# The message half of a gate, computed in the aggregation and carried in the gathered rows

## What was changed

The gate's weights for the message become one column, `gate_col` (128 x 1), made in the set-up. In `aggregate`, after the four blocks of running sums are turned back, TensorE multiplies the same four blocks by this column into `psA` (128 x 4), and ScalarE copies the result into a 129th column of the rows that go to `run_tab`; to make room in PSUM, `psV` goes from two buffers to one. In `combine` the gather fetches 129 values a row, VectorE's two reductions are gone, and ScalarE's exponential, one per block now, reads the message half from the gathered row and takes the skip half, with its sign turned in the set-up, as its bias.

```diff
...
@@ -493,15 +494,18 @@
                 fused = psD[:, P:P + DC * C].rearrange("p (c o) -> p c o", c=DC)
                 nc.vector.memset(fused_s[:, :, GW:], 0.0)
                 nc.vector.tensor_copy(fused_s[:, :, 1:GW], fused).then_inc(gates, 1)
-                nc.vector.tensor_tensor(skip_gate[:], wbeta[:, 1, :], wbeta[:, 2, :], ALU.subtract).then_inc(gates, 1)
+                nc.vector.tensor_tensor(skip_gate[:], wbeta[:, 2, :], wbeta[:, 1, :], ALU.subtract).then_inc(gates, 1)
                 nc.vector.tensor_copy(K.b_skip[:, 1:GW], K.b_kvqs[:, 3 * C:4 * C]).then_inc(gates, 1)
-                nc.vector.tensor_tensor(K.gate_w[:, 0:C], wbeta[:, 0, :], wbeta[:, 2, :], ALU.add)
-                nc.vector.memset(K.gate_w[:, C:GW], 1.0)
+                nc.vector.tensor_tensor(gate_row[:], wbeta[:, 0, :], wbeta[:, 2, :], ALU.add).then_inc(col_parts, 1)
+                dve.wait_ge(col_parts, 1)
+                nc.vector.tensor_tensor(gate_diag[:], gate_row[:], K.ident[:], ALU.mult).then_inc(col_parts, 1)
                 dve.wait_ge(gates, 3)
                 for c in range(DC):
                     nc.vector.tensor_tensor(gate_prod[:, c, :], fused_s[:, c, 1:GW], skip_gate[:], ALU.mult
                                             ).then_inc(gates, 1)
                 nc.vector.tensor_tensor(gate_prod[:, DC, :], K.b_skip[:, 1:GW], skip_gate[:], ALU.mult).then_inc(gates, 1)
+                dve.wait_ge(col_parts, 2)
+                nc.vector.tensor_reduce(K.gate_col[:], gate_diag[:], AX_X, ALU.add)
                 dve.wait_ge(gates, 4 + DC)
                 nc.vector.tensor_reduce(gate_sum[:], gate_prod[:], AX_X, ALU.add).then_inc(gates, 1)
                 dve.wait_ge(gates, 5 + DC)
@@ -1364,11 +1368,12 @@
         vT = [t.sb(f"ag_vT{s}", [P, U]) for s in range(2)]
         msg = [t.sb(f"ag_msg{s}", [P, U]) for s in range(2)]
         run = [t.sb(f"ag_run{s}", [P, U]) for s in range(4)]
-        rows = [t.sb(f"ag_rows{s}", [P, T, C]) for s in range(4)]
+        rows = [t.sb(f"ag_rows{s}", [P, T, GW]) for s in range(4)]
         pos = [t.sb(f"ag_pos{s}", [P, T], I32) for s in range(4)]
         number = [t.sb(f"ag_number{s}", [P, T, LINE], I32) for s in range(4)]
         number_clear = t.sem("ag_number_clear")
-        psV = [t.psum(f"ag_psV{s}", [P, U]) for s in range(2)]
+        psV = t.psum("ag_psV", [P, U])
+        psA = t.psum("ag_psA", [P, T])
         psW = [t.psum(f"ag_psW{s}", [P, U]) for s in range(2)]
         psG = [t.psum(f"ag_psG{s}", [P, U]) for s in range(2)]
         psR = [t.psum(f"ag_psR{s}", [P, T, C]) for s in range(2)]
@@ -1377,6 +1382,7 @@
             "ag_v_turned", "ag_v_copied", "ag_w_spread", "ag_msg_done", "ag_run_done", "ag_run_turned",
             "ag_rows_done", "ag_pos_done")
         pos_out, wg_zero = K.aggregate_pos_out, t.sem("ag_wg_zero")
+        gate_turned, gate_copied = t.sems("ag_gate_turned", "ag_gate_copied")
 
         with nc.Block() as block:
             @block.sync
@@ -1402,6 +1408,7 @@
                     done = st.back(4)
                     if done.valid():
                         done.wait(sp, rows_done)
+                        done.wait(sp, gate_copied)
                         if done.last():
                             done.back(1).wait_dma(sp, rows_out)
                         sp.dma_start(unit_rows(K.run_tab, done).rearrange("(p t) d -> p t d", t=T),
@@ -1415,9 +1422,9 @@
                 def body(st):
                     if st.valid():
                         st.wait_dma(pe, vj_in)
-                        st.wait_free(pe, v_copied)
+                        st.wait_free(pe, v_copied, slots=1)
                         for n in range(T):
-                            mm = nc.tensor.transpose(psV[st.s][:, n * P:(n + 1) * P], vj[st.slot(4)][:, n, :], K.ident[:])
+                            mm = nc.tensor.transpose(psV[:, n * P:(n + 1) * P], vj[st.slot(4)][:, n, :], K.ident[:])
                         mm.then_inc(v_turned, 1)
                     late = st.back(3)
                     if late.valid():
@@ -1427,6 +1434,11 @@
                             mm = nc.tensor.transpose(psR[late.s][:, n, :], run[late.slot(4)][:].rearrange("c (p t) -> c t p", t=T)[:, n, :],
                                                      K.ident[:])
                         mm.then_inc(run_turned, 1)
+                        late.wait_free(pe, gate_copied, slots=1)
+                        for n in range(T):
+                            mm = nc.tensor.matmul(psA[:, n:n + 1], run[late.slot(4)][:].rearrange("c (p t) -> c t p", t=T)[:, n, :],
+                                                  K.gate_col[:], start=True, stop=True)
+                        mm.then_inc(gate_turned, 1)
                     if st.valid():
                         st.wait_dma(pe, wg_in)
                         st.wait_free(pe, run_done)
@@ -1442,12 +1454,14 @@
                         st.wait(act, v_turned)
                         st.wait_free(act, msg_done)
                         nc.scalar.copy(vT[st.s][:].rearrange("c (p t) -> c t p", t=T),
-                                       psV[st.s][:].rearrange("c (t p) -> c t p", t=T)).then_inc(v_copied, 1)
+                                       psV[:].rearrange("c (t p) -> c t p", t=T)).then_inc(v_copied, 1)
                     late = st.back(3)
                     if late.valid():
                         late.wait(act, run_turned)
                         late.wait_dma_free(act, rows_out)
-                        nc.scalar.copy(rows[late.slot(4)][:], psR[late.s][:]).then_inc(rows_done, 1)
+                        nc.scalar.copy(rows[late.slot(4)][:, :, 0:C], psR[late.s][:]).then_inc(rows_done, 1)
+                        late.wait(act, gate_turned)
+                        nc.scalar.copy(rows[late.slot(4)][:, :, C], psA[:]).then_inc(gate_copied, 1)
                 sweep(act, NU, 4, 3, body, cycle=4)
 
             @block.vector
@@ -1467,7 +1481,7 @@
                     mid = st.back(1)
                     if mid.valid():
                         mid.wait(dve, msg_done)
-                        mid.wait_free(dve, run_turned, slots=4)
+                        mid.wait_free(dve, gate_turned, slots=4)
                         if mid.static and mid.j == 0:
                             first = 0.0
                         else:
@@ -1516,13 +1530,13 @@
             return [Split(t, f"cb_{name}{s}", shape) for s in range(2)]
 
         xt = [t.sb(f"cb_x{s}", [P, HT, D]) for s in range(8)]
-        ax = [t.sb(f"cb_ax{s}", [P, HT, C + GW]) for s in range(8)]
+        ax = [t.sb(f"cb_ax{s}", [P, HT, 2 * GW]) for s in range(8)]
         mr, xn = two("mr", [P, HT * 2]), two("xn", [P, HT, D])
         xnT, qnT, xmT = [two_split(n, [P, DC, HT * P]) for n in ("xnT", "qnT", "xmT")]
         qnF = two("qnF", [P, DC, HT * P])
         ex, pk, qn = two("ex", [P, HT, D]), two("pk", [P, HT, D]), two("qn", [P, HT, D])
         nrm, rn = two("nrm", [P, HT, MH]), two("rn", [P, HT, MH])
-        gp, gs, ge, beta = two("gp", [P, HT, GW]), two("gs", [P, HT]), two("ge", [P, HT]), two("beta", [P, HT])
+        ge, beta = two("ge", [P, HT]), two("beta", [P, HT])
         dif, o = two("dif", [P, HT, C]), two("o", [P, HT, C])
         oT = two_split("oT", [P, HT * P])
         x1 = [t.sb(f"cb_x1{s}", [P, HT, D]) for s in range(4)]
@@ -1541,7 +1555,7 @@
         x_in, skip_in, agg_in = t.slots("cb_x_in", 8), t.slots("cb_skip_in", 8), K.agg_in
         edge_in, y_out = t.slots("cb_edge_in", 4), t.slots("cb_y_out")
 
-        names = ("mr xn T Th Tl q ex phi pk nrm nre rn qn N Nc Nh Nl gs ge gb beta dif db o O Oh Ol F x1 bn mv ve rs "
+        names = ("mr xn T Th Tl q ex phi pk nrm nre rn qn N Nc Nh Nl ge gb beta dif db o O Oh Ol F x1 bn mv ve rs "
                  "xm M Mh Ml Y y nm mb").split()
         S = {n: t.sem("cb_" + n) for n in names}
 
@@ -1552,9 +1566,9 @@
                     slot = st.slot(8)
                     st.wait_free(sp, S["x1"], slots=8)
                     sp.dma_start(xt[slot][:], half_rows(A["x"], st)).then_inc(x_in[slot], 16)
-                    st.wait_free(sp, S["gs"], HT, slots=8)
+                    st.wait_free(sp, S["ge"], HT, slots=8)
                     st.wait_free(sp, S["o"], slots=8)
-                    sp.dma_start(ax[slot][:, :, C:], half_rows(K.skip_tab, st)).then_inc(skip_in[slot], 16)
+                    sp.dma_start(ax[slot][:, :, GW:], half_rows(K.skip_tab, st)).then_inc(skip_in[slot], 16)
                     if st.s == 0:
 
                         for half in (0, 1):
@@ -1588,7 +1602,7 @@
                     for n in range(HT):
                         col = st.s * HT + n
                         nc.gpsimd.indirect_dma_start(
-                            out=ax[st.slot(8)][:, n, 0:C], out_offset=None, in_=K.run_tab[:, :],
+                            out=ax[st.slot(8)][:, n, 0:GW], out_offset=None, in_=K.run_tab[:, :],
```

(35 more changed lines are left out.)

## The computation

```python
msg = (v[src] + e) * alpha[..., None]
out = segment_sum(msg, dst, num_segments=n).reshape(n, D_MSG)
x_r = m @ Wskip.T + bskip
beta = sigmoid(concatenate([out, x_r, out - x_r], axis=-1) @ Wbeta.T)
out = beta * x_r + (1.0 - beta) * out
return out @ W_m2n.T
```

## The kernel as it stood

| | |
|---|---|
| time, median of 3 | 3255.55 us |
| profiled execution: its time, its span | 3256.74 us, 3254.8 us |
| busy over the span | PE 91%, PEld 82%, DVE 90%, ACT 60%, POOL 73% |
| mean granted TensorE clock | 0.981 of full |
| chain that ended last, by engine | DVE 28%, issue 11%, POOL 1%, PE 1% of the span |
| `combine`: first product of the query projection (L185, xnT_low), mean | 304 ns |
| `combine`: second product (L186, xnT_high), mean | 284 ns |

### Profiler output for the unedited kernel

The page is one execution under the profiler, slowest core; times in us unless marked ns, Lnnn a source line. Parts: engine busy times, 40 slices in busy tenths (PEclk is TensorE's granted clock), DMA queues, the critical chain, the costliest instruction groups (busy, mean ns, idle before and its releaser), DMA issues. The chain is left out here.

```text
span 3254.8 us, 81190 instructions
## 1 busy us (share of the span) xinstructions
PE 2971.2 (91%) x19862; PEld 2681.2 (82%) x19862; DVE 2933.4 (90%) x8688; ACT 1962.3 (60%) x4144; POOL 2362.2 (73%) x2686
## 2 busy tenths in 40 slices
PE   1999999799999999999828869999999999999999
PEld 1766667688888888888715569999999999999998
DVE  4999999688888888888789969999999999999998
ACT  1767667222222222222237768888888888888886
POOL 2777777677777777777514458888888888888885
PEclk9999999899999999999969979999999999999999
DMA  3777777666666666666428843343444444444442
GB/s 121 245 252 256 253 255 245 207 194 194 194 193 190 190 190 191 195 193 189 124 90 267 271 124 119 119 119 117 119 119 119 119 119 119 119 119 119 119 119 79
DMA packets 331108, 543.82 MB, mean 167 GB/s; under 512 B 85654, under 2 KB 154990, under 8 KB 330930
## 3 DMA queue, kind: packets, MB, share of 16 engines
q1 hardware_dynamic: 274466, 435.32, 40.1%
q0 software_dynamic: 56448, 104.73, 14.4%
q10 hardware_dynamic: 144, 3.20, 0.2%
HBM read 330.13 MB, written 214.24 MB: 167 GB/s over the span
## 5 line engine op out<-in xcount | busy, mean ns | idle before, releaser
L862 POOL DMA_INDIRECT at_kv<-kv_tab,at_idx x392 | 398.4, 1016 | 120.1 <-issue 119.1
L1590 POOL DMA_INDIRECT cb_ax<-run_tab,cb_last_edge x392 | 385.9, 985 | 136.2 <-issue 114.9
L868 POOL DMA_INDIRECT at_qd<-q_tab,at_idx x392 | 373.5, 953 | 119.5 <-issue 112.2
L1058 ACT ACTIVATE at_ex<-at_z,minus_one 128x512 f32<-128x512 f32 x196 | 141.9, 724 | 435.1 <-DVE at_z L909 435.1
L1028 PE MATMUL at_acc<-at_xn,at_phi 128*128 128x257 f32 x1568 | 371.9, 380 | 0.0
L231 POOL DMA_INDIRECT pos_tab<-pj_number,pj_pos x294 | 291.6, 992 | 82.0 <-issue 51.6
L185 PE MATMUL at_psK<-mixks_high,at_xnT_low 128*128 128x386 f32 x784 | 297.8, 380 | 40.1 <-DVE at_z L909 39.6
L1028 PEld LDWEIGHTS at_acc<-at_xn,at_phi 128*128 128x128 f32 x1568 | 288.5, 190 | 32.7
L1843 ACT ACTIVATE cb_xm<-cb_x,cb_mb,cb_rs 128x256 f32<-128x256 f32 x392 | 214.6, 595 | 142.3 <-POOL cb_mb L1609 142.3
L186 PE MATMUL at_psK<-mixks_low,at_xnT_high 128*128 128x386 f32 x784 | 266.0, 339 | 0.0
L187 PE MATMUL at_psK<-mixks_high,at_xnT_high 128*128 128x386 f32 x784 | 265.9, 339 | 0.0
(11 more groups left out here) (293 smaller groups left out, 10862.8 us busy)
## 6 DMA issues: line engine op xcount, KB each, us to landing
pj_x<-in_x_dram SPq DMA_DIRECT2D x98, 512.0 KB, 3.3
kv_tab<-pj_pr SPq DMA_DIRECT2D x98, 512.0 KB, 2.7
at_x<-in_x_dram SPq DMA_DIRECT2D x98, 512.0 KB
cb_x<-in_x_dram SPq DMA_DIRECT2D x196, 256.0 KB, 2.7
out_dram<-cb_y SPq DMA_DIRECT2D x196, 256.0 KB
skip_tab<-at_skip SPq DMA_DIRECT2D x98, 258.0 KB, 3.4
cb_ax<-skip_tab SPq DMA_DIRECT2D x196, 129.0 KB, 3.0
q_tab<-pj_pr SPq DMA_DIRECT2D x98, 256.0 KB, 2.9
```

The lines of the kernel that those rows point to most:

```text
L862: nc.gpsimd.indirect_dma_start(out=kv[st.slot(6)][:, n, :], out_offset=None, in_=K.kv_tab[:, :], in_offset=bass.IndirectOffsetOnAxis(ap=id ...
L868: nc.gpsimd.indirect_dma_start(out=qd[st.slot(6)][:, n, :], out_offset=None, in_=K.q_tab[:, :], in_offset=bass.IndirectOffsetOnAxis(ap=idx ...
L1590: nc.gpsimd.indirect_dma_start(out=ax[st.slot(8)][:, n, 0:C], out_offset=None, in_=K.run_tab[:, :], in_offset=bass.IndirectOffsetOnAxis(ap ...
```

## Timing with the edit

Run time went up by 3.1%.

The changed kernel takes 3359.81 us (median of 4 runs, 3354.55 to 3363.46) against 3257.78 us for the kernel before beside it: 1.0313 times, 95% interval 1.0298 to 1.0329. It was forecast 11 us faster than before and is 102 us slower. The profiled execution has a span of 3356.6 us against 3254.8, and a mean granted TensorE clock of 0.982 against 0.981.

A forecast was written before the change was run, and what follows sets the result against it. It took VectorE, by little ahead of a full TensorE, to bound the final stage, and VectorE the aggregation. Sum: 3255.5 - 16 (final stage) + 5 (aggregation) = 3244.5 us, range 3228 to 3260.

The forecast's parts named there:

- the one for the aggregation: Aggregation: the added weight loads and single psV cost 0.05 us per unit, 98 x 0.05 = 5 us lost.
- four more strided weight loads ... add about 0.5 us: Aggregation, per unit: loads of 208 ns each add about 0.5 us, bringing TensorE to 2.1 us if nothing overlaps.
- The prediction's rival: Aggregation: loads do not overlap, 2.27 us per unit behind TensorE, 29 us lost against 16 gained, 3268 us; slower 0.15.
- The remark that part of TensorE's busy time is pipeline tail: Aggregation: part of TensorE's busy time is pipeline tail, so only 0.05 us per unit was taken as lost.
- the price for all 82 us arriving, 3175 us: Final stage: were TensorE not full, VectorE's whole 82 us could arrive, giving 3175 us; held unlikely.
- The chain through the single psV: Aggregation: a transposition, its 1.08 us copy and the next transposition chain through one psV, about 1.9 us with hand-offs.
- The term for the final stage: Final stage: gate reductions leave VectorE, TensorE then sets the pace at about 6.70 us; gain 196 x 0.08 = 16 us.
- 0.08 us of slack per half unit: Final stage: TensorE's wait for VectorE, from 304 ns against 284 ns, four to a half unit.

## Looking back

### Why the prediction was wrong

The prediction took 16 us off the final stage and added 5 us to the aggregation. Both terms missed, and the one for the aggregation decided the outcome.

**The failed step: "four more strided weight loads ... add about 0.5 us" per unit of the aggregation, of which 0.05 us would count.** They took 1.77 us per unit. TensorE's other work in a unit takes 1.36 us from start to start, so 0.61 of the 1.97 us of a unit were free, and the other 1.16 us all counted. The main cause of the slowdown is these gate products in the aggregation: with them and the copy of their result taken out, and everything else of the change left in, the kernel took 3252.7 us, 0.9994 of the kernel before, instead of 3359.8. The aggregation grew by 108 us, from 1.97 to 3.13 us per unit in its steady part, and the rest of the kernel gave 6 us back.

The 0.5 us was too small by a factor of 3.5, for two reasons, each shown:

- The number. Four f32 products became eight pairs of load and product (784 in the trace for 392 in the code), while the f32 transpositions stay single. The price was taken from transpositions, which are not doubled. The page before showed the doubling: the attention's accumulation (L1028) has 8 products per unit in the code, 784 in all, and 1568 in the page.

```profile
L1028 PE MATMUL at_acc<-at_xn,at_phi 128*128 128x257 f32 x1568 | 371.9, 380 | 0.0
```

- The price of one. A load of 128 columns that lie four elements apart comes every 0.22 us as weights of a product. With neighbouring columns instead, the same eight pairs took 0.82 us per unit instead of 1.77, and the kernel 3264.4 us instead of 3359.8, 10 us above the kernel before and not 102. The transpositions of the same strided data hardly show this: four take 0.49 us, against 0.44 for four of neighbouring columns, and only the mean of their loads, 208 ns against 142 before the change, was a sign. Why the stride costs so much in a product stays open. The loads of neighbouring columns in the kernel before:

```profile
L1420 PEld LDWEIGHTS ag_psV<-ident,ag_vj 128*128 128x128 f32 x392 | 43.7, 142 | 79.1 <-DMA ag_vj<-vj_tab 43.3 <-ACT ag_vT L1444 28.5 <-issue 3.2
```

The Trainium skill (TensorE: Matmul & The Clock Gate, "LDWEIGHTS (loading the stationary operand)") puts a load at its columns divided by 1.2 in ns; that gives an estimate of 107 ns for 128 columns. As the distance from one load and product pair to the next, the packed ones agree, at 0.10 us (a single load's mean is 193 ns, as loads overlap: eight lie within 0.98 us); the strided ones, at 0.22 us, do not, and there the measurement decides.

**The prediction's rival named the right engine, and was priced too low.** It said that the loads might not overlap and the aggregation go to 2.27 us per unit behind TensorE, 3268 us. TensorE did take over, at 3.13 us. The doubling and the stride were missing there too, and four loads of 208 ns without overlap are 0.83 us, which on top of the prediction's 1.62 us of TensorE makes 2.45, not 2.27. The remark that part of TensorE's busy time is pipeline tail was right: its 1.62 us per unit by busy time are 1.36 from start to start, and 0.5 us more would have fitted into 1.97. So it is the size of the term that failed. (A smaller slip: the price for all 82 us arriving, 3175 us, is not its own sum, as 3255.5 - 82 is 3173.5.)

**The chain through the single psV did not bind.** The prediction put the chain of a transposition, its copy and the next transposition through one buffer at about 1.9 us per unit. With one psV and no gate products a unit took 1.98 us, against 1.97 with two.

**The term for the final stage was mis-sized.** The direction held: of the 82 us of VectorE's time, those of the two gate reductions, almost nothing arrived, because TensorE was nearly full too. Leaving out the TensorE product that adds the output bias moved the kernel before by nothing that can be measured (0.9994, interval 0.9984 to 1.0004) and the changed kernel by 32 us, so after the change TensorE is the limit, and before it was not. But 0.08 us of slack per half unit was read from a first query product of 304 ns against 284 for the next, and after the change, with VectorE's result there 0.97 us ahead, it is 306 against 284. So it is not a wait for VectorE; it is what the first product after transpositions looks like here. Another group shows the same: with the bias product gone, the first product into psF comes right behind transpositions, and the mean of its group goes from 282 ns to 301, in pages of the changed kernel with and without the bias:

```profile
L185 PE MATMUL cb_psF<-G_high,cb_qnT_low 128*128 128x256 f32 x784 | 220.8, 282 | 0.0
```

```profile
L185 PE MATMUL cb_psF<-G_high,cb_qnT_low 128*128 128x256 f32 x784 | 235.6, 301 | 0.0
```

The stage gained 5.6 us between the two profiled executions, 0.03 us per half unit, not 16. In the three other kernels that have the changed final stage whole (without the gate products, with packed weights, with the operands exchanged) it ran for 1350.7, 1350.9 and 1352.2 us, against 1355.5 before the change, so the gain is 3 to 6 us.

The busy share would not have told: in the final stage TensorE is busy for 399.48 of 400 us before and 399.63 after. The Trainium skill (Perfetto Trace Analysis, opening note) calls matmul busy time a bad metric for how close a kernel is to its limit, since matmuls are pipelined. The trace agrees: in the kernel before, without the bias product and at the same 6.77 us per half unit, TensorE still reads 397.69 of 400 us. The chain that ended last is no proof by itself either: in that kernel it runs through TensorE for 34% of the span, although the time did not change.

### What to carry to other kernels

Before TensorE is given work, count how its rows appear in the page: here a plain f32 product shows twice as many instructions as the code has, and a transposition was no measure of its price. Look at how the stationary operand (the one that is loaded as weights) lies in memory: here the step from one column to the next decided between 3264 and 3360 us. And when two engines are both full, the slack of one is read best by leaving out some of its work and watching the period, since the busy times of both stay near 100%.

### What the runs showed of the hardware that was not expected

- As the weights of a plain f32 product, 128 columns four elements (16 bytes) apart came every 0.22 us, neighbouring ones every 0.10 us; in a transposition the same strided blocks came every 0.12 us.
- With strided weights a product of one column took as long as one of 257 columns with neighbouring weights: the attention's plain f32 instructions of 257 columns came 0.217 us apart (eight in 1.90 us, the last of 0.38; kernel before), the gate's of one column 0.22. With neighbouring weights those of one column came every 0.10 us.

```profile
1003.95 1.90 PE L1028 MATMUL at_acc<-at_xn,at_phi 128*128 128x257 f32 x8
```

- With the running sums streamed past the column instead of loaded, 512 f32 columns took 0.43 us per instruction, and there are two instructions.
- Some short VectorE instructions became longer when two reductions had gone from among them: the two-element `cb_nm` went from 203 ns to 290 in the final stage (2100 to 2500 us, before and after), and VectorE's busy time there fell only from 399.27 to 391.85 of 400 us. What makes them longer was not tested.

```profile
L1683 DVE TENSOR_SCALAR cb_nm<-cb_mv 128x2 f32<-128x2 f32 x59 | 12.0, 203 | 0.0
```

```profile
L1688 DVE TENSOR_SCALAR cb_nm<-cb_mv 128x2 f32<-128x2 f32 x59 | 17.1, 290 | 0.0
```
